# Position logits of rows and columns in one group of matmuls, on four quarters of the array

### What does this kernel compute?

```python
qkv = (x.reshape(B, S, dim) @ qkv_w + qkv_b).reshape(B, S, 3, nh, hd)   # nh = 12 heads, hd = 64, S = 2304
q, k, v = (qkv[0], qkv[1], qkv[2])
attn = jnp.einsum('bqc,bkc->bqk', q * scale, k)
Rh = _get_rel_pos(h, rel_pos_h)
Rw = _get_rel_pos(w, rel_pos_w)
r_q = q.reshape(B * nh, h, w, hd)
rel_h = jnp.einsum('bhwc,hkc->bhwk', r_q, Rh)
rel_w = jnp.einsum('bhwc,wkc->bhwk', r_q, Rw)
attn = (attn.reshape(B * nh, h, w, h, w) + rel_h[:, :, :, :, None] + rel_w[:, :, :, None, :]).reshape(B * nh, S, S)
attn = jax.nn.softmax(attn, axis=-1)
out = (attn @ v).reshape(B, nh, h, w, hd)
```

### Which lines change?

A group now holds 8 rows and the 8 columns of the same numbers, for both heads, and the matmuls of a row and a column alternate. For the row logits a head keeps its own half of the array's columns; for the column logits it writes the other half, so the four matmuls of a number (row, column, two heads) lie on the four 64 x 64 quarters. There are still six groups of 32 matmuls to a head pair. The row logits go to one PSUM bank of a group and the column logits to the other, so ScalarE and VectorE handle each group by two instructions of half the width. Row stores have half the size and are twice as many, from three buffers; the column logits have two buffers, the second of which shares its memory with two tensors of the beginning of the stage.

```diff
--- before.py
+++ after.py
@@ -193,12 +193,11 @@
 AGGREGATED, GROUP_MEAN, MEAN, DEVIATION, WITHIN, GROUP_VAR, GROUP_RSTD, SHIFT = range(1, 9)
 KT3 = KT // KG
 VSLOTS3 = 2 * KT3
-RQ = 16
-RB = RQ // 2
-RG = H // RQ
-RGROUPS = 2 * RG
+RB = 8
+RGROUPS = H // RB
+NWB = 2
 FIRST_SLOT = 5
-NHL, NXN, NHB, NGB = 3, 3, 2, 3
+NHL, NXN, NHB, NGB = 3, 3, 3, 3
 VHALVES = 2
 WPIECES = 3
 VN = C // VHALVES
@@ -443,7 +442,6 @@
 
         sb = tensor_in(ctx, "left")
         ind = sb("ind", [P, CT, GROUPS])
-        indT = sb("indT", [GROUPS, C])
         ident = shared.ident
         qb = sb("qk_bias", [P, 2 * PAIRS])
         stats = sb("stats", [P, CT, NTG, 6])
@@ -465,10 +463,12 @@
 
         with ExitStack() as early:
             sb = tensor_in(early, "left")
-            xn = sb("xn", [P, NXN, QMAX])
             row = sb("q_row", [P, 2, S])
-            w_hl = sb("column_split", [P, 2, S], F32R)
-            h_hl = sb("row_split", [P, NHB, 2, RQ * W], F32R)
+            w_hl = sb("column_split", [P, NWB, 2, S], F32R)
+            h_hl = sb("row_split", [P, NHB, 2, RB * W], F32R)
+        late = w_hl[:, NWB - 1].bitcast(F32).rearrange("p i q -> p (i q)")
+        xn = late[:, 0:NXN * QMAX].rearrange("p (n q) -> p n q", n=NXN)
+        indT = late[0:GROUPS, NXN * QMAX:NXN * QMAX + C]
         sb = tensor_in(ctx, "left")
         wv = sb("wv_split", [P, VHALVES, 2, CT, VN], F32R)
         wvraw = sb("wv_raw", [P, CT, VN])
@@ -510,7 +510,7 @@
         rel_hi = sem("rel_hi")
         rel_lo = sem("rel_lo")
         h_stored = [sem(f"row_stored{i}") for i in range(NHB)]
-        w_stored = sem("column_stored")
+        w_stored = [sem(f"column_stored{i}") for i in range(NWB)]
         wv_loaded = sem("wv_loaded")
         wvh_set = sem("wvh_set")
         wv_split = sem("wv_split_done")
@@ -543,25 +543,25 @@
 
             return psP[n] if n < 2 else psG[n // 2 - 1][:, n % 2] if n < EARLY else psP[n % 2]
 
-        def row_groups(o, g):
-
-            return o * RG + min(g, RG)
-
-        def rel_bank(n):
-
-            return psG[n % NGB][:, :, 0:RB * W]
-
-        def rel_logits(o, g):
-
-            bank = rel_bank(o * RGROUPS + g)
-            return bank if g < RG else bank.rearrange("p i (w h) -> p i w h", w=RB)
-
-        def rel_split(o, g, part):
-
-            if g < RG:
-                return h_hl[:, row_groups(o, g) % NHB, part].rearrange("p (i q) -> p i q", i=2)
-            first = (g - RG) * RQ
-            return w_hl[:, part].rearrange("p (h i w) -> p i w h", i=W // RB, w=RB)[:, first // RB:first // RB + 2]
+        def rel_head(axis, s):
+
+            half = s if axis == 0 else 1 - s
+            return slice(half * D, (half + 1) * D)
+
+        def rel_bank(o, g, axis):
+
+            return psG[(o * RGROUPS + g) % NGB][:, axis, 0:RB * W]
+
+        def rel_logits(o, g, axis):
+
+            bank = rel_bank(o, g, axis)
+            return bank if axis == 0 else bank.rearrange("p (w h) -> p w h", w=RB)
+
+        def rel_split(o, g, axis, part):
+
+            if axis == 0:
+                return h_hl[:, (o * RGROUPS + g) % NHB, part]
+            return w_hl[:, o % NWB, part].rearrange("p (h w) -> p w h", w=W)[:, g * RB:(g + 1) * RB]
 
         def guest_bank(what):
             return psG[FIRST_AT[what] % NGB]
@@ -581,10 +581,11 @@
                 def load_wv(vh):
                     if vh == 0:
 
-                        sp.wait_ge(rel_lo, NREL_ALL)
-                        sp.wait_ge(w_stored, PAIRS * WPIECES * 32)
+                        sp.wait_ge(rel_lo, 2 * NREL_ALL)
+                        for i in range(NWB):
+                            sp.wait_ge(w_stored[i], PAIRS // NWB * WPIECES * 32)
                         for i in range(NHB):
-                            sp.wait_ge(h_stored[i], PAIRS * RG // NHB * 32)
+                            sp.wait_ge(h_stored[i], NREL_ALL // NHB * 32)
                         sp.wait_ge(lo_set, PRODUCT_AT[PAIRS, QC - 1] + 1)
                     else:
                         sp.wait_ge(wv_split, vh)
@@ -604,19 +605,20 @@
                                          src[:, part].rearrange("p (j n) -> p j n", j=KG)).then_inc(hl_stored[n % NHL], 16)
 
                 def store_rel(o, g):
-                    if g < RG:
-                        sp.wait_ge(rel_lo, o * RGROUPS + g + 1)
-                        b = row_groups(o, g) % NHB
-                        for s in range(2):
-                            sp.dma_start(relH[o, s].rearrange("a r q -> r a q")[:, :, g * RQ * W:(g + 1) * RQ * W],
-                                         h_hl.bitcast(F32)[s * D:s * D + H, b]).then_inc(h_stored[b], 16)
+                    n = o * RGROUPS + g
+                    sp.wait_ge(rel_lo, 2 * n + 1)
+                    for s in range(2):
+                        at = rel_head(0, s).start
+                        sp.dma_start(relH[o, s].rearrange("a r q -> r a q")[:, :, g * RB * W:(g + 1) * RB * W],
+                                     h_hl.bitcast(F32)[at:at + H, n % NHB]).then_inc(h_stored[n % NHB], 16)
 
                 def store_columns(o, piece):
                     cols = slice(piece * S // WPIECES, (piece + 1) * S // WPIECES)
-                    sp.wait_ge(rel_lo, (o + 1) * RGROUPS)
+                    sp.wait_ge(rel_lo, 2 * (o + 1) * RGROUPS)
                     for s in range(2):
-                        sp.dma_start(relW[o, s].rearrange("a r q -> r a q")[:, :, cols], w_hl.bitcast(F32)[s * D:s * D + W, :, cols]
-                                     ).then_inc(w_stored, 16)
+                        at = rel_head(1, s).start
+                        sp.dma_start(relW[o, s].rearrange("a r q -> r a q")[:, :, cols],
+                                     w_hl.bitcast(F32)[at:at + W, o % NWB, :, cols]).then_inc(w_stored[o % NWB], 16)
 
                 for half in range(2):
                     for ct in range(half * HC, (half + 1) * HC):
@@ -739,17 +741,17 @@
                         pe.wait_ge(biased, PRODUCT_AT[o and o + 1, QC - 1] + 1)
                     if n >= NGB:
 
-                        pe.wait_ge(rel_lo, n - NGB + 1)
-                    axis, first = g // RG, g % RG * RQ
-                    for u in range(RQ):
-                        r = first + u
-                        for s in range(2):
-
-                            head = slice(s * D, (s + 1) * D)
-                            q = row[head, o % 2].rearrange("p (h w) -> p h w", w=W)
-                            mm = nc.tensor.matmul(rel_bank(n)[head, u // RB, u % RB * W:(u % RB + 1) * W],
-                                                  rev[head, axis, H - 1 - r:H - 1 - r + D],
-                                                  q[:, r] if axis == 0 else q[:, :, r], start=True, stop=True)
+                        pe.wait_ge(rel_lo, 2 * (n - NGB + 1))
+                    for u in range(RB):
+                        r = g * RB + u
+                        for axis in range(2):
+                            for s in range(2):
+
+                                head = slice(s * D, (s + 1) * D)
+                                q = row[head, o % 2].rearrange("p (h w) -> p h w", w=W)
+                                mm = nc.tensor.matmul(rel_bank(o, g, axis)[rel_head(axis, s), u * W:(u + 1) * W],
+                                                      rev[head, axis, H - 1 - r:H - 1 - r + D],
+                                                      q[:, r] if axis == 0 else q[:, :, r], start=True, stop=True)
                     mm.then_inc(rel_product, 1)
 
                 def product_part(n, cts, groups):
@@ -807,7 +809,7 @@
                         pe.wait_ge(guest_read, at - NGB + 1)
                     elif at == 0:
 
-                        pe.wait_ge(rel_lo, NREL_ALL)
+                        pe.wait_ge(rel_lo, 2 * NREL_ALL)
                     kind, i = what
                     if kind == "unit":
                         unit(i)
@@ -882,13 +884,12 @@
 
                     n = o * RGROUPS + g
                     act.wait_ge(rel_product, n + 1)
-                    if g < RG:
-                        m = row_groups(o, g)
-                        if m >= NHB:
-                            act.wait_ge(h_stored[m % NHB], m // NHB * 32)
-                    elif g == RG and o >= 1:
-                        act.wait_ge(w_stored, o * WPIECES * 32)
-                    nc.scalar.activation(rel_split(o, g, 0), rel_logits(o, g), ACT.Copy).then_inc(rel_hi, 1)
+                    if n >= NHB:
+                        act.wait_ge(h_stored[n % NHB], n // NHB * 32)
+                    nc.scalar.activation(rel_split(o, g, 0, 0), rel_logits(o, g, 0), ACT.Copy).then_inc(rel_hi, 1)
+                    if g == 0 and o >= NWB:
+                        act.wait_ge(w_stored[o % NWB], o // NWB * WPIECES * 32)
+                    nc.scalar.activation(rel_split(o, g, 1, 0), rel_logits(o, g, 1), ACT.Copy).then_inc(rel_hi, 1)
 
                 group_std(0)
                 normalise(EARLY_X)
@@ -995,9 +996,10 @@
 
```

(7 more changed lines are left out.)

### What did one profiled run look like?

The page is one execution under the profiler, slowest core; times in us unless marked ns, Lnnn a source line. Parts: engine busy times, 40 slices in busy tenths (PEclk is TensorE's granted clock), DMA queues, the critical chain, the costliest instruction groups (busy, mean ns, idle before and its releaser), DMA issues. The chain is left out here.

```text
span 1919.3 us, 29231 instructions; the slowest of 8 cores (1901.9 to 1919.3 us)
## 1 busy us (share of the span) xinstructions
PE 1826.3 (95%) x10734; PEld 1268.9 (66%) x10734; DVE 1421.5 (74%) x1684; ACT 719.7 (38%) x1364; POOL 228.6 (12%) x383
## 2 busy tenths in 40 slices
PE   4899999989989999999999999999999999999987
PEld 3788888889955565565656566556566664565667
DVE  6733434469868898899979988999889996665633
ACT  1423222100034344444444444444444444554431
POOL 0000000000011112111221212122211111111000
PEclk9899999989999999999999999999999999999988
DMA  6356576735355636444553447354644437532103
GB/s 189 100 170 190 157 211 178 197 87 149 102 125 124 139 93 161 106 115 102 120 135 97 112 100 174 83 125 101 139 114 122 97 85 171 125 84 66 45 20 114
DMA packets 189749, 236.23 MB, mean 123 GB/s; under 512 B 28359, under 2 KB 172639, under 8 KB 189307
## 3 DMA queue, kind: packets, MB, share of 16 engines
q1 hardware_dynamic: 155889, 187.77, 38.1%
q0 software_dynamic: 15104, 34.48, 7.0%
q10 hardware_dynamic: 18615, 12.12, 2.4%
HBM read 166.00 MB, written 68.27 MB: 122 GB/s over the span
## 5 line engine op out<-in xcount | busy, mean ns | idle before, releaser
L1656 ACT ACTIVATE attend_prob<-attend_s 128x480 f32<-128x480 f32 (+1 forms) x1080 | 540.0, 553 | 630.1 <-PE attend_s L1575 623.9
L1698 DVE TENSOR_REDUCE attend_part_max<-attend_guest 128x1 f32<-128x768 f32 x540 | 507.5, 950 | 111.6 <-PE attend_guest L1464 110.5
L1730 DVE TENSOR_TENSOR attend_prob_sum<-attend_prob_sum,attend_prob 128x960 f32<-128x960 f32 (+1 forms) x480 | 541.0, 1127 | 31.5 <-ACT attend_prob L1656 28.2
L1543 PE MATMUL attend_sum<-attend_prob,space 128*64 128x480 f32 (+1 forms) x2160 | 479.7, 565 | 0.0
L1574 PE MATMUL attend_s<-space 128*128 128x480 f32 (+1 forms) x1080 | 416.8, 386 | 32.4 <-DMA space<-row_logits_scratch 18.0
L1575 PE MATMUL attend_s<-space 113*128 113x480 f32 x864 | 330.7, 383 | 0.0
L1464 PEld LDWEIGHTS attend_guest<-ka,qa 128*128 128x128 f32 x1080 | 183.9, 190 | 177.7 <-issue 104.4
L1464 PE MATMUL attend_guest<-ka,qa 128*128 128x384 f32 x1080 | 298.7, 364 | 0.0
L1543 PEld LDWEIGHTS attend_sum<-attend_prob,space 128*64 128x64 f32 x2160 | 134.3, 137 | 220.3 <-issue 138.1
L1574 PEld LDWEIGHTS attend_s<-space 128*128 128x128 f32 x1080 | 204.4, 189 | 105.0 <-issue 38.3
L764 PE MATMUL prepare_product<-space,prepare_w_split 128*128 128x480 f32 (+1 forms) x1008 | 231.3, 386 | 7.8 <-DVE space L970 4.2
(11 more groups left out here) (150 smaller groups left out, 1214.2 us busy)
## 6 DMA issues: line engine op xcount, KB each, us to landing
space<-k_split_scratch SPq DMA_DIRECT2D x108, 192.0 KB, 4.4
space<-row_logits_scratch SPq DMA_DIRECT2D x600, 30.0 KB
space<-q_split_scratch SPq DMA_DIRECT2D x48, 360.0 KB
q_split_scratch<-prepare_qk_split SPq DMA_DIRECT2D x24, 480.0 KB, 4.8
k_split_scratch<-prepare_qk_split SPq DMA_DIRECT2D x48, 240.0 KB, 4.2
space<-q_split_scratch SPq DMA_DIRECT2D x48, 240.0 KB
row_logits_scratch<-prepare_row_split SPq DMA_DIRECT2D x36, 288.0 KB, 4.6
column_logits_scratch<-prepare_column_split SPq DMA_DIRECT2D x36, 288.0 KB, 4.8
```

Source lines behind the costliest of these rows:

```text
L1543: mm = nc.tensor.matmul(psO[s * D:(s + 1) * D, 0:QN[c]], v[:, v_tile(t), s * D:(s + 1) * D], prob[:, (n * SLOTS + m) % NPB, s, 0:QN[c]], s ...
L1656: nc.scalar.activation(prob[:, (n * SLOTS + m) % NPB, s, 0:QN[c]], psS[(2 * m + s) % NSB][:, 0:QN[c]], ACT.Exp).then_inc(exped, 1)
L1698: nc.vector.tensor_reduce(part_max[:, half, t, j:j + 1], psG[g][:, :, 0:HN], mybir.AxisListType.XY, ALU.max).then_inc(guest_read, 1)
L1730: nc.vector.tensor_tensor(sums, sums, prob[:, buf, :, 0:QN[c]], ALU.add).then_inc(added, 1)
```

### What were the times without the change?

| | |
|---|---|
| median of 3 runs | 1934.59 us (1929.09 to 1938.75) |
| profiled execution, slowest core's span | 1919.3 us |
| span of the eight cores | 1901.9 to 1919.3 us |
| mean granted clock of TensorE, eight cores | 0.982 to 0.987 |
| TensorE busy | 1826.3 us (95%) |
| VectorE busy | 1421.5 us (74%) |
| ScalarE busy | 719.7 us (38%) |
| groups of position logits, TensorE | 94.7 to 298.3 us |

### What did the forecast say?

TensorE, busy throughout the position logits at full clock, was taken to bound the kernel; 36 bursts falling from 86 to 59 us give 27 us less, other engines nothing: 1908 us, range 1894 to 1930.

### Did it help?

Change in run time: -1.7%.

| | before | after |
|---|---|---|
| median time | 1934.59 us (1929.09 to 1938.75) | 1904.0 us |
| ratio | | 0.9834, 95% interval [0.9813, 0.9855] |
| profiled execution, slowest core's span | 1919.3 us | 1901.9 us |
| first to last record of the position logits | 203.6 us (94.7 to 298.3) | 170.8 us (core 1), 182.7 us (core 7) |

A forecast was written before the change was run, and what follows sets the result against it.

The forecast's parts named there:

- its sum: Position logits on TensorE: mixed bursts give 27 us less; ScalarE's 8.0 us of waits for column stores count nothing.
- The step that was mis-sized: Mixed burst of the position logits: 25 to 26 ns a record, 1.65 us, 59 us in all instead of 86.
- The prediction's full estimate: Four quarters, each as fast as before: four records in 88 ns, 1.4 us a burst, 50 us in all, 36 less.
- Strided reads: Position-logit column bursts take 2.80 us against 1.99 for rows because reading q with a stride holds its quarter, not the sequencer.
- The way to the other side: Position logits: shared q reading keeps bursts at 2.4 us, extra stores delay products some 10 us: 1945 us; slower given 0.05.

### Why was the prediction right, and where its sum was off?

**Where the time is set.** The prediction said that TensorE is busy in every microsecond from the first to the last position logit, at the full clock, so that its own work sets the time and no wait of another engine counts. Busy it was, in every window of the stretch. The full clock did not hold in the first measurement, where six of eight cores of the changed kernel were granted 0.81 for most of the stretch. When both kernels were measured once more beside each other, with 1.00 in the whole stretch on all cores of the changed one, the stretch was 170.8 us, 32.8 us less than the 203.6 us in the profile of before, and the time fell by 33.4 us (1919.08 to 1885.69). From the last position logit to the last q and k product, 73.7 us (298.3 to 372.0) and 73.3 us (264.5 to 337.8) went by, before and after: nothing was given back there. The products' matmuls in the two profiles (first and last start at the end of the numbers):

```profile
L764 PE MATMUL prepare_product<-space,prepare_w_split x1008: 335/379/769, 28.5 to 372.0; 128*128 128x480 f32 x132, 128*128 128x384 f32 x36
L766 PE MATMUL prepare_product<-space,prepare_w_split x1008: 335/380/769, 28.0 to 337.8; 128*128 128x480 f32 x132, 128*128 128x384 f32 x36
```

**The main cause.** Four quarters of the array at work in place of two. A group's matmuls of the position logits are a burst of 64 records. With the four quarters alone undone (the column logits put back on their head's own half of the array's columns) and everything else of the change kept, a burst took 2.27 us and the stretch 199.4 us; with them, 1.50 us and 170.8 us. That is 28.6 us of the 32.8. The time was 0.9973 of the kernel before without them (1914.46 us) and 0.9828 with them (1885.69 us), each beside the kernel before on its own chip. The remaining 4 us are those of alternating rows and columns: 2.27 us for a burst on two quarters against (1.99 + 2.80)/2 = 2.40 us for the bursts of rows alone and of columns alone. The smaller copies and stores and the second column buffer come with that kernel too and have no visible share beyond it. One column buffer was not tried with the mixed groups; by the order of the program it could not go through, since ScalarE would need it for the first group of a head pair, while SyncE issues the last piece of the pair before only behind the row store of the second group, which ScalarE copies later.

**The step that was mis-sized.** The prediction put the mixed burst at 1.65 us, between what four quarters, each as fast as before, would give (1.4 us) and the 31 ns a record that it took for the closest spacing in the trace, and so 27 us for 36 bursts. It measured 1.50 us: 36 x (2.40 - 1.50) = 32.4 us. The caution was misplaced, and it came from a mean read as a spacing: 31 ns is 1.99 us over 64. The single records of that row burst start in pairs, one on each quarter, 7 ns apart, with 51 ns to the next pair. So nothing in the trace spoke for a floor near 31 ns, and with the columns read from neighbouring elements the four quarters started a record every 16.9 ns in the mean. The single starts in the traces, at the full clock:

| reads | quarters | burst, us | burst over 64 records, ns | from a quarter's record to its next, ns |
|---|---|---|---|---|
| rows | 2 | 1.99 | 31 | 58 |
| columns | 2 | 2.80 | 44 | 84 |
| alternating | 2 | 2.27 | 35.5 | 66 in the mean |
| alternating | 4 | 1.50 | 23.4 | 58 rows, 84 columns |
| all like rows | 4 | 1.08 | 16.9 | 58 |

With four, each quarter thus keeps the pace that it had with two. The row quarters run ahead, and the column quarters end the burst: the last eight records of every burst are as long as those of the bursts of columns alone (about 257 ns, against 218 ns for rows). The prediction's full estimate, 16 times a column's 88 ns, was the right model but for the end of a burst: the 88 ns are 84 ns and a share of the 0.19 us from the last record's start to the next product's, and this gap does not shrink with more quarters. From the first to the last start a column burst of before takes 2.62 us and the mixed one 1.31 us, exactly half; with the gap, 1.50 us and not 1.41.

The page "TensorEngine Tiling (Array Packing)" of the Trainium skill says under Key Properties that different tiles can load weights and multiply in parallel; the 2.27 us that became 1.50 agree.

**Strided reads.** That the stride and not the number of instructions makes column bursts longer was read from the two kinds of burst and confirmed by changing the reads alone, in a kernel whose column matmuls read rows: 1.50 to 1.08 us. The page "SBUF — State Buffer" of the Trainium skill says, in its section on the DMA port swizzle, that an access which crosses to a new 16-byte line pays a penalty; queries 192 bytes apart cross one each time, and the runs agree in direction. They don't show whether that is the mechanism.

**The way to the other side.** The prediction's rival was that the two quarters which share 64 rows of the array would also share the reading of q, so that row and column matmuls follow one another and the burst stays at 2.4 us. It measured 1.50 us, with 58 and 84 ns from record to record as on quarters that share no rows. That the twice as many row stores would hold back the products by some 10 us did not come either: the stretch shrank by 32.8 us where the bursts lost 32.4.

**Range and time.** 1904.0 us lay in the range, 4 us under the forecast. That it came so close is in part luck: the bursts gave 5 us more than the sum had, and in the first measurement the six cores at 0.81 took 181 to 183 us for the stretch instead of 171, and so lost 10 to 12 us again. What the timed executions of before lost there can't be read, since the profile of before shows no lower clock in that stretch; but both kernels took longer than in the later measurement, 1934.59 against 1919.08 us and 1904.0 against 1885.69 us, and the ratio was the same within its interval (0.9834 and 0.9828).

### What carries over to other kernels?

Small float32 matmuls of 64 x 64 are worth laying on all four quarters, also when two of them read from the same 64 partitions: pair two independent sets of products whose heads can swap halves of the output. Where TensorE is busy without a gap, what the bursts lose arrives in the time whole. Take the pace from the starts of one quarter's own records (58 ns for rows, 84 ns for columns here) and not from a burst's length over its records with fewer quarters, leave the gap behind a burst (0.15 to 0.19 us here) as it is, and expect the quarters with strided reads to end the burst: reading neighbours it was 1.08 us, with half the matmuls strided 1.50 us.

### What did the runs show of the hardware?

- Four 64 x 64 quarters ran side by side with no cost to each other: 58 ns from record to record where the reads are contiguous and 84 ns where they are 192 bytes apart, with two quarters at work and with four, also for quarters that read from the same 64 partitions.
- The bursts hardly felt the granted clock: 1.49 us at 1.00 and 1.52 us at 0.81, while 18 matmuls of 480 columns at 128 x 128 went from 4.13 to 4.65 us. From record to record of a quarter, the contiguous reads did feel it, 58 ns at 1.00 (core 1) becoming 67 ns at 0.81 (core 7); the strided ones, which end the burst, went from 84 to 85 ns. What paces strided reads of 48 float32 elements is thus hardly TensorE's clock; what it is was not measured.
- In the first measurement the lower clock came on six of eight cores of the changed kernel's profiled execution; in the later ones, the changed kernel on one chip and the one with denser bursts (1.08 us for 64 records) on two had 1.00 in the whole stretch. It began at about 63 us on two cores and 82 us on four, before their first position logits at 95.6 us and later, so the changed bursts didn't start it. What did stays open.
- Copies whose writes lie 192 bytes apart took 857 ns (median) on ScalarE for 384 elements a partition, against 492 ns for neighbouring ones; both had room, as there is a burst every 4.7 us (170.8 us over 36).
